# Turning the softmax weights with one VectorE block transpose and four ScalarE copies, with weights split once, in a macaron block (MoE, attention, MoE)

### What is the reference?

```python
x = x + 0.5 * ffn(layernorm(x))      # x: (4, 512, 128) f32; 8 experts, top 2 by softmax, and a shared one
x = x + attn(layernorm(x))           # 16 heads of 64
x = x + 0.5 * ffn(layernorm(x))

def attn(x):                         # per batch and head, key blocks j of 64, scanned in order
    q, k, v = x @ Wq, x @ Wk, x @ Wv
    for j in range(8):
        s = q @ k[j].T / 8
        m_new = max(m, s.max(-1))
        p = exp(s - m_new)
        alpha = exp(m - m_new)
        l_new = alpha * l + p.sum(-1)
        o = (alpha * o + p @ v[j]) / l_new      # divides by l_new in EVERY step
        m, l = m_new, l_new
    return o @ Wo
```

### Which lines change?

- **Turn of c.** `rows` is one transpose of 128x128, which turns each 32x32 block in place: the 17 values of the queries of group a then lie in partitions 32a to 32a+16. `c_rows` on ScalarE becomes four copies, each 17 partitions by 128 elements, one for each group, written to every fourth run of 32 columns.
- **Chain of c.** The sum over later blocks is left to the matmul of `add_c`: the rows of `k_hb` hold ones wherever a block counts (a staircase) in place of one block each. The scan `back`, the first subtraction and the second write of c go; the high and low parts lie interleaved. `nm` becomes the last column of `dd`.
- **Weights.** GpSimd splits wq, wk and wv whole during the first feed-forward stage; the parts (3 MB) go to DRAM (`w_split`), and SyncE loads the slices from there, 256 KB for each pair and 256 KB for each turn.
- **Marks for GpSimd.** `halves(2, 1)` also waits for the running sums of the unit before, and `halves(3, 0)` for the prefix maxima of the unit.
- **Order.** The calls on VectorE, ScalarE and TensorE are put in another order.

Cut to its core (the removed splitting of the weights, and the rename of `nm` and `st`, are left out):

```diff
-        ctT = [oT[HD + n * SUB:HD + (n + 1) * SUB, (B * PAIRS - 1) * S:B * PAIRS * S]
-               for n in range(2)]
+        ctT = [oT[:, (B * PAIRS - 1) * S + n * P:(B * PAIRS - 1) * S + (n + 1) * P] for n in range(2)]
+        wqkv = oT[:, 3072:3072 + 3 * H * HD].rearrange("d (n c) -> d n c", n=3)
+
+        parts = oT[:, 9216:9216 + 6 * H * HD].rearrange("d (n c) -> d n c", n=6)
         xs_hi = sb("xs_hi", [D, S], fp32r)
         xs_lo = sb("xs_lo", [D, S], fp32r)
-        w_hi = sb("w_hi", [D, 2, P], fp32r)
-        w_lo = sb("w_lo", [D, 2, P], fp32r)
-        wv_hi = sb("wv_hi", [D, 2 * P], fp32r)
-        wv_lo = sb("wv_lo", [D, 2 * P], fp32r)
+        w4 = sb("w4", [D, 4, P], fp32r)
+        w_hi, w_lo = w4[:, 0:2, :], w4[:, 2:4, :]
+        wv2 = sb("wv2", [D, 2, 2 * P], fp32r)
+        wv_hi, wv_lo = wv2[:, 0, :], wv2[:, 1, :]
...
+            def load_wqk(p):
+                sp.dma_start(raw(w4[:, :, :]), w_split[:, 0:4, ds((p % PAIRS) * P, P)]).then_inc(wqk_s, 16)
+
+            def load_wv(i):
+                sp.dma_start(raw(wv2[:, :, :]), w_split[:, 4:6, ds((i % (H // NU)) * (2 * P), 2 * P)])\
+                  .then_inc(wv_s, 16)
...
                     k_copies(s, 0, qk0_s)
+                    if is_pair(p + 1):
+                        load_wqk(p + 1)
...
                     v_copy(0)
-
+                    if is_turn(i + 2):
+                        load_wv(i + 2)
+
+            sp.wait_ge(parts_s, 6)
+            sp.dma_start(w_split, parts).then_inc(parts_out_s, 16)
+            sp.wait_ge(parts_out_s, 16)
+            load_wqk(0)
+            load_wv(0)
...
                 step(pool.memset(tile, value))
             blv = block_raw.rearrange("r (j k) -> r j k", k=BLK)
-            for twin in range(2):
-                step(pool.affine_select(out=blv, in_=blv, compare_op=ALU.not_equal, fill=1.0,
-                                        base=C0 - HD + twin * NBLK, pattern=[[1, NBLK], [0, BLK]],
-                                        channel_multiplier=-1))
-            for tile, at, value in ((reset0, 0, 0.0), (reset1, NBLK - 1, 0.0), (far0, 0, FAR)):
+
+            step(pool.affine_select(out=blv, in_=blv, compare_op=ALU.is_ge, fill=0.0, base=-1,
+                                    pattern=[[-2, NBLK], [0, BLK]], channel_multiplier=1))
...
             def pair_of_units(i, s):
                 def halves(k, g):
                     n = unit(i, s + k)
-                    if is_unit(n):
-                        pool.wait_ge(e_s, 2 * n + g + 1)
-                        past(pool, bsum_s, 2 * n + g - 1)
-                        ev = e_sb[:, g, :].rearrange("p (j k) -> p j k", k=BLK)
-                        hv = half[:, g, :, :]
-                        pool.tensor_tensor(hv, ev[:, :, 0:BLK // 2], ev[:, :, BLK // 2:BLK], ALU.add)\
-                            .then_inc(half_s, 1)
-
-                job = v_split(i + 1) if s == 0 and is_turn(i + 1) else None
-                if job:
-                    split_hi(*job)
+                    if not is_unit(n):
+                        return
+
+                    if (k, g) == (2, 1):
+                        past(pool, ln_in, n)
+                    if (k, g) == (3, 0):
+                        pool.wait_ge(pm_s, n + 1)
+                    pool.wait_ge(e_s, 2 * n + g + 1)
+                    past(pool, bsum_s, 2 * n + g - 1)
+                    ev = e_sb[:, g, :].rearrange("p (j k) -> p j k", k=BLK)
+                    pool.tensor_tensor(half[:, g, :, :], ev[:, :, 0:BLK // 2], ev[:, :, BLK // 2:BLK],
+                                       ALU.add).then_inc(half_s, 1)
+
                 halves(2, 0)
-                if job:
-                    split_lo(*job)
-                job = qk_split(pair(i, s + 6)) if is_pair(pair(i, s + 6)) else None
-                if job:
-                    split_hi(*job)
                 halves(2, 1)
-                if job:
-                    split_lo(*job)
                 halves(3, 0)
                 halves(3, 1)
             pool.wait_ge(split_s, 2)
             pool.tensor_tensor(w1_lo[:, :], w_raw, raw(w1_hi[:, :]), ALU.subtract).then_inc(split_s, 1)
             pool.wait_ge(wa_in_s, 16 * 4)
-            job = qk_split(0)
-            split_hi(*job)
-            split_lo(*job)
+            pool.wait_ge(x_s, 1)
+            for n in range(3):
+                hi, lo = (n, 2 + n) if n < 2 else (4, 5)
+                pool.tensor_copy(parts[:, hi, :].bitcast(fp32r), wqkv[:, n, :]).then_inc(parts_s, 1)
+                pool.wait_ge(parts_s, 2 * n + 1)
+                pool.tensor_tensor(parts[:, lo, :].bitcast(fp32r), wqkv[:, n, :], parts[:, hi, :],
+                                   ALU.subtract).then_inc(parts_s, 1)
...
                 def c_rows(k):
                     m = unit(i, s + k)
                     if is_unit(m):
-                        act.wait_ge(c_s, m + 1)
+                        act.wait_ge(ct_s, m + 1)
                         past(act, sT_ps, QT * (m - NU + 1))
-                        nc.scalar.activation(q_lc[(s + k) % NU][HD:CR, :], ctT[k % 2][0:CR - HD, :],
-                                             ACT.Copy)\
-                            .then_inc(cT_s, 1)
+                        to = q_lc[(s + k) % NU][HD:CR, :].rearrange("r (t a i) -> r a t i", t=QT, i=SUB)
+                        for a in range(P // SUB):
+                            rows = slice(a * SUB, a * SUB + CR - HD)
+                            ins = nc.scalar.activation(
+                                to[:, a], ctT[k % 2][rows, :].rearrange("r (t i) -> r t i", i=SUB), ACT.Copy)
+                        ins.then_inc(cT_s, 1)
...
                 weighted(0, 0)
+                exps(2, 0)
+                q_hi()
                 weighted(0, 1)
-                exps(2, 0)
                 logs(1)
-                q_hi()
                 exps(2, 1)
+                k_hi()
+                weighted(0, 2)
+                c_rows(1)
+                weighted(0, 3)
                 last_output()
-                weighted(0, 2)
-                weighted(0, 3)
-                c_rows(1)
-                k_hi()
                 weighted(1, 0)
+                logs(2)
                 weighted(1, 1)
                 exps(3, 0)
-                logs(2)
                 weighted(1, 2)
-                weighted(1, 3)
                 exps(3, 1)
                 c_rows(2)
                 v_part()
+                weighted(1, 3)
...
                 def prefix_maxima(k):
-                    if is_unit(unit(i, s + k)):
-                        marks["pm"] = post(V.tensor_tensor_scan(pm, far0[:, :], bmax[:, k % 2, :], FAR,
-                                                                ALU.add, ALU.max))
-
-                def differences(k):
                     m = unit(i, s + k)
                     if is_unit(m):
-                        need(marks["pm"])
+                        past(dve, dd_s, m)
+                        V.tensor_tensor_scan(mm, far0[:, :], bmax[:, k % 2, :], FAR,
+                                             ALU.add, ALU.max).then_inc(pm_s, 1)
+
+                def differences(k):
+
+                    m = unit(i, s + k)
+                    if is_unit(m):
+                        dve.wait_ge(pm_s, m + 1)
                         dve.wait_ge(nm_s, 2 * m + 2)
-                        marks["dd"] = post(V.tensor_tensor(tiles(dd), tiles(pm), each(nm[:, k % 2, :]),
-                                                           ALU.add))
+                        V.tensor_tensor(dd[:, k % 2, :, 0:NBLK - 1], tiles(mm)[:, :, 0:NBLK - 1],
+                                        dd[:, k % 2, :, NBLK - 1:].broadcast_to([P, QT, NBLK - 1]),
+                                        ALU.add).then_inc(dd_s, 1)
                 def running_sums(k):
                     m = unit(i, s + k)
                         V.tensor_tensor_scan(lsum, reset0[:, 0:QT * NBLK], bsum[:, :], 0.0,
                                              ALU.mult, ALU.add).then_inc(ln_in, 1)
-                def weights(k):
-                    m = unit(i, s + k)
-                    if not is_unit(m):
-                        return
-                    nm_m = nm[:, k % 2, :]
-                    dve.wait_ge(ln_s, m + 1)
-                    need(marks["dd"])
-                    step(V.tensor_tensor(lsum, lsum, dd, ALU.subtract))
-                    step(V.tensor_tensor_scan(back[:, ::-1], reset1[:, ::-1], lsum[:, ::-1], 0.0,
-                                              ALU.mult, ALU.add))
-                    V.tensor_tensor(ctile[:, :, 1:1 + NBLK].bitcast(fp32r), each(nm_m), tiles(back),
-                                    ALU.subtract)
-                    step(V.tensor_tensor(tiles(c), each(nm_m), tiles(back), ALU.subtract))
-                    step(V.tensor_tensor(ctile[:, :, 1 + NBLK:1 + 2 * NBLK].bitcast(fp32r), tiles(c),
-                                         ctile[:, :, 1:1 + NBLK], ALU.subtract))
-
```

(126 more changed lines are left out.)

### What does the profiler show before the change?

One profiled execution on the slowest core, in us unless ns is written; L12 is line 12 of the kernel. 1 busy time (PEld: TensorE's weight loads), 2 busy tenths in 40 slices (PEclk: granted clock), 3 DMA queues, 4 the chain that ended last, 5 costly groups with the idle time before them and its releaser, 6 DMA issues.

```text
span 737.7 us, 12810 instructions
## 1 busy us (share of the span) xinstructions
PE 644.2 (87%) x2920; PEld 416.8 (57%) x2920; DVE 632.6 (86%) x1767; ACT 481.0 (65%) x872; POOL 228.2 (31%) x254
## 2 busy tenths in 40 slices
PE   1799936998998998999999999989989988996997
PEld 0599824655555555555555555555555543446996
DVE  7677767999999999999999999999999994376776
ACT  2333415887888888878878888878888875123332
POOL 6100003344444435443444443434444341000000
PEclk9999958899999999999999999999999999998999
DMA  7000016545556545565554655445565440000000
GB/s 225 14 1 2 0 32 139 144 128 121 140 132 162 131 100 149 120 160 121 131 133 116 157 131 146 128 115 140 132 162 130 102 115 0 1 0 1 16 14 28
DMA packets 60308, 72.29 MB, mean 98 GB/s; under 512 B 7680, under 2 KB 31488, under 8 KB 60288
## 3 DMA queue, kind: packets, MB, share of 16 engines
q1 hardware_dynamic: 57632, 70.81, 38.2%
q10 hardware_dynamic: 2656, 1.25, 0.7%
HBM read 4.40 MB, written 1.05 MB: 7 GB/s over the span
## 4 chain that ended last, share of the span: by engine, by line
DVE 57%; PE 24%; issue 14%; ACT 2%; DVEq 1%; DMA 1%; SPq 0%; ACTq 0%
DVE bmax L744 20%; DVE oT L794 8%; DVE bsum L736 6%; PE psB L904 6%; DVE st L778 5%; PE psY L904 3%; DVE st L779 3%; PE psA L1106 3%; PE psA L869 2%; PE psA L871 2%; PE psA L870 2%; DVE st L753 2%; DVE ctile L784 2%; DVE st L783 2%; DVE nm L748 1%
## 5 line engine op out<-in xcount | busy, mean ns | idle before, releaser
L345 POOL TENSOR_TENSOR half<-e_sb 128x512 f32<-128x512 f32 x128 | 163.6, 1278 | 206.7 <-ACT e_sb L444 200.2
L444 ACT ACTIVATE e_sb<-psA,nm 128x512 f32<-128x512 f32 x256 | 162.1, 685 | 8.6 <-DVE nm L748 5.0
L744 DVE TENSOR_REDUCE bmax<-psA 128x16 f32<-128x1024 f32 x128 | 154.3, 1205 | 3.6 <-PE psA L982 2.6
L455 ACT ACTIVATE pT<-psB 128x512 f32<-128x512 f32 x256 | 139.0, 597 | 3.7 <-PE psB L1000 3.7
L1000 PE MATMUL psB<-q_lc,k_hb 81*128 81x512 f32 x256 | 91.5, 439 | 37.0 <-ACT q_lc L500 36.8
L961 PE MATMUL psY<-pT,v_st 128*64 128x512 f32 x512 | 123.8, 605 | 0.0
L991 PE MATMUL psB<-q_hh,k_hl 128*128 128x512 f32 x256 | 95.3, 412 | 1.7 <-ACT pT L455 1.7
L1000 PEld LDWEIGHTS psB<-q_lc,k_hb 81*128 81x128 f32 x256 | 41.4, 191 | 91.3 <-ACT q_lc L500 64.5
L415 ACT ACTIVATE e_sb<-psA 128x512 f32<-128x512 f32 x72 | 42.6, 598 | 74.5 <-PE psA L871 72.1
L500 ACT ACTIVATE q_lc<-oT 17x512 fp32r<-17x512 f32 x64 | 40.0, 626 | 76.9 <-DVE oT L794 76.8
L977 PE MATMUL psA<-k_hl,q_hh 128*128 128x512 f32 x256 | 81.7, 400 | 4.9 <-DMA k_hl<-qk_pair 2.2
(11 more groups left out here) (130 smaller groups left out, 971.7 us busy)
## 6 DMA issues: line engine op xcount, KB each, us to landing
q_hh<-qk_pair SPq DMA_DIRECT2D x128, 128.0 KB, 2.3
k_hl<-qk_pair SPq DMA_DIRECT2D x128, 128.0 KB, 2.3
q_lc<-qk_pair SPq DMA_DIRECT2D x64, 128.0 KB, 2.3
k_hb<-qk_pair SPq DMA_DIRECT2D x64, 128.0 KB, 2.3
v_st<-v_next SPq DMA_DIRECT2D x32, 256.0 KB, 2.6
xs_hi<-xT_hi SPq DMA_DIRECT2D x15, 256.0 KB, 2.3
xs_lo<-xT_lo SPq DMA_DIRECT2D x15, 256.0 KB, 2.4
x<-in_L_attn_x SPq DMA_DIRECT2D x4, 256.0 KB, 3.9
```

Source lines behind the costliest of these rows:

```text
L345: pool.tensor_tensor(hv, ev[:, :, 0:BLK // 2], ev[:, :, BLK // 2:BLK], ALU.add)\
L444: ins = nc.scalar.activation(e_sb[:, g, (q % 2) * S:(q % 2 + 1) * S], psA[:, q, :], ACT.Exp, bias=nm[:, k % 2, q:q + 1])
L455: nc.scalar.activation(pTs[u_k][:, k, :], psB[k % 2][:, :], ACT.Exp)\
L744: step(V.tensor_reduce(bmax_n[:, g * 2 * NBLK:(g + 1) * 2 * NBLK], psA[:, 2 * g:2 * g + 2, :].rearrange("p t (j k) -> p (t j) k", k=BLK), ...
```

### How fast was the old version?

| | before |
|---|---|
| measured time | 741.24 us (739.33 to 741.44) |
| the profiled execution's time, span | 739.53 us, 737.7 us |
| mean granted clock of TensorE | 0.974 of full speed |
| TensorE busy (matmuls) | 644.2 us, 87% of the span |
| VectorE busy | 632.6 us, 86% |
| ScalarE busy | 481.0 us, 65% |
| GpSimd busy | 228.2 us, 31% |
| DMA: moved, mean rate | 72.29 MB, 98 GB/s |

### What happened to the run time?

The edit saved 2.9% of the run time.

The changed kernel takes 719.77 us (median of 4 runs, 715.94 to 723.75) against 741.34 us for the kernel before on the same chip: ratio 0.971, 95% interval 0.9641 to 0.9779. That is 21.6 us less, inside the forecast range.

The account below looks back on a forecast made before the run. The prediction took VectorE to bound attention at 7.81 us a unit, then ScalarE at 7.0 us of work, 96% busy, so 7.35 us a unit. Saving 0.46 us over 64 units, 29 us, it forecast 713 us, between 694 and 735.

Parts of the forecast that it names:

- VectorE is the bound, and one transpose of 128x128 lasts as long as one of 32x128: Attention: VectorE works 7.47 of 7.81 us a unit; one large transpose replaces four of 305 ns, saving 0.91 us.
- 1.7 us a unit are taken from VectorE: Attention: three transposes (0.91 us), a scan (0.33), a subtraction (0.18) and 0.3 from the marks go; VectorE needs about 5.8.
- ScalarE pays 0.55 us and needs 7.0 us a unit: Copies of c: four small ones take 1.2 us in place of 0.63, raising ScalarE from 6.47 to 7.0 us a unit.
- ScalarE is the new bound, with TensorE close behind: Attention: ScalarE at 7.0 us a unit, TensorE at most 7.15.
- run 96% busy: Attention: the new bound, ScalarE, is busy 96% of the time as VectorE was, so a unit takes 7.35 us.
- ScalarE's waits for the turn should shrink: Path from sums to `add_c`: loses 0.9 us, gains 0.55, so ScalarE's waits of 32.4 us in 200 shrink.
- The loads from DRAM stay off the path: Weight slice loads in attention: they add about a fifth to a DMA share of 0.52, and stay off the path.
- Splitting the weights may slow the feed-forward stage by 2 us: Feed-forward stage: GpSimd, idle there, splits the weights whole, which may slow VectorE by 2 us.
- The strongest case for slower: Copies of c: four at 0.6 us each make ScalarE 8.25 us a unit, kernel about 770 us; chance of slower 0.11.

### Why the prediction held, and where its steps missed

The forecast was 713 us (694 to 735), faster; the measured time is 719.8 us.

**The main cause.** VectorE set the pace of attention, and the change relieved it. In 400 to 500 us its busy time fell from 95.59 to 85.34 us, and the pipeline from the first to the last exp shrank from 495.7 to 472.0 us. The gain stops at 21.6 us because two other things hold the kernel once VectorE is off the path: ScalarE's work, which the four small copies raise, and the ring of copies of q and k from one buffer through SyncE's queue, beside which the weight loads run. With one copy in place of the four (c of three groups of queries left out) the kernel took 710.2 us, with the weight slices loaded only once 709.0, and with both 690.2, at TensorE's floor of 7.0 us a unit. So the two hold it side by side: 9.5 and 10.8 us alone, 29.6 together, and within attention 5.1, 6.8 and 25.8 us, in one profiled execution of each.

**"VectorE is the bound, and one transpose of 128x128 lasts as long as one of 32x128": right.** It took 306 ns against 305. The kernel before with the turn of c alone changed as here took 720.9 us, as much as the whole change gives, and VectorE's busy time over a unit fell from 7.50 to 6.86 us.

**"1.7 us a unit are taken from VectorE": too much.** VectorE's busy time over a unit is 7.50 us before and 6.35 after (382.55 us in 51 units, 341.21 in 53.75, from 150 to 550 us), 1.15 less. The sum took off three transposes, a scan and a subtraction, and 0.3 us of the time that a small VectorE instruction stands behind GpSimd, which the marks (GpSimd's two extra waits) were to give back. The subtraction for c did fall from 619 to 217 ns, but it took 195 with the marks left out, so they aren't the reason; what they shortened is the scan of the prefix maxima, 718 ns without them and 224 with. And the wait came up in `differences` (181 to 684 ns), which accounts for most of the shortfall. With the four transposes put back and all else as changed, `differences` took 182 ns, as the longer transposes hid GpSimd's addition. The Trainium skill says, in "SBUF — State Buffer", section "Who interferes with whom", that VectorE and GpSimd share one pair of ports under an exclusive lock, and that a VectorE instruction with two inputs in SBUF contends with a GpSimd instruction that reads SBUF; the trace agrees, as `differences`, which reads two tensors in SBUF, took 1.17 us beside a running addition of GpSimd and 0.19 without.

**"ScalarE pays 0.55 us and needs 7.0 us a unit": right in size, by two misses that cancel.** A small copy was put at 375 ns with an overlap of 0.1 us between neighbours; it took 308 ns with no overlap, so that four take 1.26 us where the sum had 1.2. ScalarE worked 6.51 us a unit before (332.06 us in 51 units) and 6.98 after (375.08 in 53.75). The Trainium skill, in "ScalarE: Activation LUTs", section "What ACT_TABLE_LOAD costs", gives an activation with immediate scale and bias 186 ns + 0.833 ns for each element, an estimate of 293 ns for 128 elements; the trace has 308. The same section of the Trainium skill says that neighbours overlap by about 93 ns; four copies in a row took 1.26 us, over four times 308 ns, so here they did not.

**"ScalarE is the new bound, with TensorE close behind": only in part.** Taking 0.63 us a unit from it, 40 us in all, brought 9.5 us, and ScalarE then waited for the copy of v (14.3 us in 200) and for TensorE (6.4). TensorE was as close as said: with both holds gone it worked without a gap at 7.0 us a unit. The sum let the new bound run 96% busy, as VectorE had, and so put a unit at 7.35 us. ScalarE was busy 94% of the time, and a unit took 7.44 (400 us over 53.75 units): 0.09 us more, which over 64 units is 5.8 of the 6.8 us that the forecast was short.

**"ScalarE's waits for the turn should shrink": right.** Before, ScalarE waited 32.4 us in 200 for the transposes; after, all its idle time ahead of the copies of c is 1.6 us.

**"The loads from DRAM stay off the path": wrong, and the largest miss.** The prediction looked at the DMA share (0.52 before, 0.64 after), which has room. What it missed is the queue that the loads share: the load stands ahead of the copy of v and of six copies of q and k, the next pair's q waits for the last of them, and the copy of v lands 0.6 us later (3.2 us against 2.6). Loading the slices once brought 10.8 us, more than the 6.8 us that the forecast was short. Whether the place in the queue or the traffic of the loads costs the time stays open.

**"Splitting the weights may slow the feed-forward stage by 2 us": it didn't.** The first exp came at 115.1 us against 116.9. Not foreseen was that from the last exp to the end it takes 3.1 us more (128.2 against 125.1). There the granted clock of TensorE was 0.86 over 25 us, against 1.00 before. In the eight kernels measured, the three with a lowered clock there took 128.2 to 130.2 us from the last exp to the end, the five at 1.00 took 123.8 to 125.3. What lowered it isn't shown.

**The strongest case for slower**, that a copy of 128 elements costs as much as one of 512, is out: 308 ns against 626.

**What adds up to less than its parts.** The turn alone in the kernel before gave 21.3 us (720.9 against 742.2), all the rest without the turn 27.8 us (714.5), and together they give 21.6. Each relieves VectorE far enough for something else to take over: from first to last exp the kernel before took 495.7 us, with the turn alone 472.3, with all the rest but the turn 470.9, and with both 472.0. On top of the rest, the turn takes 0.45 us a unit from VectorE (6.80 to 6.35) and gives ScalarE some 0.55 (6.42 to 6.98), and attention stays as long. The intervals of 0.9629 (0.9585 to 0.9674) and 0.971 (0.9641 to 0.9779) overlap a little, so it isn't shown that the turn costs time there; in the profiled executions what the changed kernel takes longer lies behind the last exp, where its clock was lower. Whether the shorter chain, the order or the marks carry most of the 27.8 us wasn't tried; with the marks left out the kernel took 724.3 us, which with its interval doesn't tell them from nothing.

### What carries over to other kernels?

Before moving work from the busiest engine to the next, add up the new busy time of all engines and follow the issuing queue as an engine of its own: here loads of 0.4 us of issue, in front of copies that a buffer waits for, cost 10.8 us at a DMA share of 0.64, together with their traffic. Two changes that relieve the same engine don't add; time each alone, and take away one suspected hold at a time and then both, because of two parallel holds each alone seems worth little. Look at a stage's length beside the whole time, and at the granted clock behind it. When an instruction on VectorE gets shorter, look at what it had been hiding, such as a GpSimd operation that the next instruction then waits for.

### What did the runs show of the hardware?

- ScalarE's copies of 17x128 from SBUF took 308 ns each and 1.26 us for four in a row, with no overlap, while two exps of 128x512 from PSUM took 1.27 us at 694 ns each and overlapped by about 0.1. One copy of 17x512 that reads 128 elements four times took 630 ns, so here the cost went with the elements written and the number of instructions.
- A transpose of 128x128 on VectorE took 306 ns, one of 32x128 305: four times the partitions cost nothing.
- A small VectorE addition with both operands in SBUF took 0.19 us, and 1.17 us when it began 0.15 us after a GpSimd addition of 1.27 us.
- A copy of 256 KB within SBUF landed in 3.2 us (median) with a load of 256 KB from DRAM in the same queue in some of its issues just before, and in 2.6 without.
- In three of eight profiled executions the granted clock of TensorE was 0.80 to 0.86 over the 25 us from the last exp on. In one of them it was 0.50 from 592 to 594 us, and eight matmuls (the products by v) took 3.28 us there, in place of 1.94 some 5 us before.
